# Joined and reordered stack transfers, latent keys lifted two chunks ahead, and a second bank for the experts' down products

## The edit

Stack loads take both halves of the heads in one transfer, so 6 transfers a stack instead of 12, and 2 instead of 4 for the masks ("open"). The keys and the mask of sequence 1 are loaded after the barrier, its queries between the store and the loads of the mask, and the flags of its keys ahead of the barrier. In the latent keys, ACT lifts chunk c + 2 at the end of step c and POOL subtracts the weights of step c - 1. In the experts, every second routed tile has its down product in `small_ps`.

```diff
--- before.py
+++ after.py
@@ -483,30 +483,42 @@
         @block.gpsimd
         def _(pool):
             cos = w["trig"][:, 0:1, :].to_broadcast([P, 2, T])
+
+            def low(c):
+                pool.wait_ge(wp_high, c + 1)
+                pool.tensor_tensor(wp[:, 1, piece(c)], raw[:, piece(c)], wp[:, 0, piece(c)].bitcast(F32), ALU.subtract).then_inc(wp_low, 1)
+
             for c in range(4):
                 pool.wait_ge(kv_ready, c + 1)
                 wait(pool, split_done, c - 1)
                 pool.tensor_tensor(rot[:, c % 2, :].rearrange("p (b t) -> p b t", b=2),
                                    kv[:, c % 2, :].rearrange("p (b t) -> p b t", b=2), cos, ALU.mult).then_inc(cos_done, 1)
-                pool.wait_ge(wp_high, c + 1)
-                pool.tensor_tensor(wp[:, 1, piece(c)], raw[:, piece(c)], wp[:, 0, piece(c)].bitcast(F32), ALU.subtract).then_inc(wp_low, 1)
+                if c:
+                    low(c - 1)
+            low(3)
 
         @block.scalar
         def _(act):
             act.wait_ge(small, 96)
             act.copy(wl[:, 0, :, :].rearrange("p k n -> p (k n)"), wl_raw[:, :]).then_inc(wl_split, 1)
-            for c in range(4):
+            def lift(c):
                 act.wait_ge(lat_done, c + 1)
                 if c >= 2:
                     act.wait_ge(val_done, c - 1)
                     act.wait_ge(rot_chain, 4 * (c - 2) + 3)
                 act.activation(kv[:, c % 2, :], lat_ps[c % 2][:, :], ACT.Identity, bias=bl[:, 0:1]).then_inc(kv_ready, 1)
-                act.wait_ge(wp_in, 16)
+
+            lift(0)
+            lift(1)
+            act.wait_ge(wp_in, 16)
+            for c in range(4):
                 act.copy(wp[:, 0, piece(c)], raw[:, piece(c)]).then_inc(wp_high, 1)
                 act.wait_ge(rot_chain, 4 * c + 3)
                 act.copy(w["krot"][:, 0, c * CH:(c + 1) * CH], rot[:, c % 2, :]).then_inc(khigh, 1)
                 act.wait_ge(val_done, c + 1)
                 act.copy(w["v32"][:, 2 * c:2 * c + 2, :], val_ps[c % 2][:, :].rearrange("p (b n) -> p b n", b=2)).then_inc(val_out, 1)
+                if c + 2 < 4:
+                    lift(c + 2)
 
         @block.vector
         def _(dve):
@@ -1005,6 +1017,10 @@
         def pair(b):
             return slice(b * 2 * D, (b + 1) * 2 * D)
 
+        def y_bank(i):
+
+            return small_ps if i >= NT and i % 2 else y_ps
+
         def row_out(eng, i):
 
             if i < NT:
@@ -1213,11 +1229,11 @@
                     if i >= ADDS:
                         row_out(act, i - ADDS)
                     if job[1] == "shared":
-                        act.copy(y[:, r, :], y_ps[:, 0:D]).then_inc(y_out, 1)
+                        act.copy(y[:, r, :], y_bank(i)[:, 0:D]).then_inc(y_out, 1)
                     else:
                         n = tile_number(i)
                         act.wait_ge(weight_ready, n + 1)
-                        act.activation(y[:, r, :], y_ps[:, 0:D], ACT.Copy, scale=weight[:, n % 8:n % 8 + 1]).then_inc(y_out, 1)
+                        act.activation(y[:, r, :], y_bank(i)[:, 0:D], ACT.Copy, scale=weight[:, n % 8:n % 8 + 1]).then_inc(y_out, 1)
                 if job := at(pos, LU):
                     i, r = job[0], job[0] % 2
                     act.wait_ge(up_done, i + 1)
@@ -1503,11 +1519,11 @@
                 if job := at(pos, LD):
                     i, r = job[0], job[0] % 2
                     pe.wait_ge(h_low, i + 1)
-                    wait(pe, y_out, i)
+                    wait(pe, y_out, i - 1 if i > NT else i)
                     e = NE if job[1] == "shared" else offsets.pop(i)
                     products = ((0, 0, down[0]), (0, 0, down[1]), (0, 1, down[0]), (1, 0, rest), (1, 1, rest))
                     for n, (k, part, w) in enumerate(products):
-                        mm = pe.matmul(y_ps[:, 0:D], ht[:, r, part, k * P:(k + 1) * P], w[:, ds(e * D, D)],
+                        mm = pe.matmul(y_bank(i)[:, 0:D], ht[:, r, part, k * P:(k + 1) * P], w[:, ds(e * D, D)],
                                        start=n == 0, stop=n == len(products) - 1)
                     mm.then_inc(down_done, 1)
                 for q in range(len(PARTS)):
@@ -1520,23 +1536,26 @@
 ODD = P // 2
 
 
-def load_stacks(sp, m, stack, of, half, n, done):
-
-    pairs = HALF // 2
-    hs = slice(half * pairs, (half + 1) * pairs)
+def load_stacks(sp, m, stack, of, n, done):
+
     for j, part in enumerate(((0, 1, 0), (0, 0, 1))[of]):
-        heads = m.io["qk_scratch"][of, part, half, :, ds(n * T, T)].rearrange("(h u d) t -> u d h t", h=pairs, u=2)
+        heads = m.io["qk_scratch"][of, part, :, :, ds(n * T, T)].rearrange("f (h u d) t -> u d (f h) t", u=2, d=HD)
         for u in range(2):
-            sp.dma_start(stack[ODD * u + j * HD:ODD * u + (j + 1) * HD, hs, :].bitcast(F32), heads[u]).then_inc(done, 16)
-
-
-def load_open(sp, m, stack, half, n, done):
-
-    pairs = HALF // 2
-    heads = m.io["open_scratch"][ds(n * HEADS1 + half * HALF, HALF), :, :].rearrange("(h u) k t -> u k h t", u=2)
+            sp.dma_start(stack[ODD * u + j * HD:ODD * u + (j + 1) * HD, :, :].bitcast(F32), heads[u]).then_inc(done, 16)
+
+
+def load_open(sp, m, stack, n, done):
+
+    heads = m.io["open_scratch"][ds(n * HEADS1, HEADS1), :, :].rearrange("(h u) k t -> u k h t", u=2)
     for u in range(2):
-        sp.dma_start(stack[ODD * u + 3 * HD:ODD * u + STACK, half * pairs:(half + 1) * pairs, :].bitcast(F32), heads[u]
-                     ).then_inc(done, 16)
+        sp.dma_start(stack[ODD * u + 3 * HD:ODD * u + STACK, :, :].bitcast(F32), heads[u]).then_inc(done, 16)
+
+
+def load_flags(sp, flags, stack, done):
+
+    for u in range(2):
+        sp.dma_start(stack[ODD * u + 3 * HD:ODD * u + STACK + 1, :, :].bitcast(F32),
+                     flags[:, :].bitcast(F32).rearrange("k (o t) -> k o t", o=1).to_broadcast([3, HALF, T])).then_inc(done, 16)
 
 
 def windowed_projections(nc, m, a):
@@ -1577,10 +1596,8 @@
         @block.sync
         def _(sp):
             sp.wait_ge(flags_ready, 1)
-            for u in range(2):
-                sp.dma_start(a["stacks"][1][ODD * u + 3 * HD:ODD * u + STACK + 1, :, :].bitcast(F32),
-                             flags[:, :].bitcast(F32).rearrange("k (o t) -> k o t", o=1).to_broadcast([3, HALF, T])
-                             ).then_inc(stacks_in, 16)
+            load_flags(sp, flags, a["stacks"][1], stacks_in)
+            load_flags(sp, flags, a["next_stacks"][1], stacks_in)
 
             def store(of, c):
                 sp.wait_ge(low, of * JOBS + 2 * c + 2)
@@ -1590,8 +1607,7 @@
 
             def load(of):
                 sp.wait_ge(stored[of][0], 64)
-                for half in range(2):
-                    load_stacks(sp, m, a["stacks"][of], of, half, 0, stacks_in)
+                load_stacks(sp, m, a["stacks"][of], of, 0, stacks_in)
 
             for c in range(NCH):
                 store(0, c)
@@ -1600,17 +1616,12 @@
             for c in range(1, NCH):
                 store(1, c)
             load(1)
-            for of in range(2):
-                for half in range(2):
-                    load_stacks(sp, m, a["next_stacks"][of], of, half, 1, a["ahead_in"])
             sp.wait_ge(ready, 4)
             sp.dma_start(m.io["open_scratch"], shut[:, :, :].bitcast(F32)).then_inc(open_stored, 16)
+            load_stacks(sp, m, a["next_stacks"][0], 0, 1, a["ahead_in"])
             sp.wait_ge(open_stored, 16)
-            for half in range(2):
-                load_open(sp, m, a["stacks"][0], half, 0, stacks_in)
-            for half in range(2):
-                load_open(sp, m, a["next_stacks"][0], half, 1, a["ahead_in"])
-            sp.wait_ge(stacks_in, 16 * 2 * (1 + 12 + 2))
+            load_open(sp, m, a["stacks"][0], 0, stacks_in)
+            sp.wait_ge(stacks_in, 16 * (4 + 12 + 2))
             for of in range(2):
                 sp.wait_ge(stored[of][1], 64)
 
@@ -1753,7 +1764,7 @@
     ZERO = 128.0
     JOBS = HEADS1 + 1
     RING = 3
-    LOADS = 28
+    LOADS = 14
     LST, LPV, LCOPY, LBACK, LNORM, LSUM = 11, 12, 13, 13, 14, 15
     FIRST = PAIRS + LSUM
     HXN, HTURN, HUP, HHID, HDOWN, HOUT, HADD = 0, 1, 2, 3, 5, 11, 12
@@ -1840,26 +1851,22 @@
 
         @block.sync
         def _(sp):
-            for r in range(1, RING):
-                for u in range(2):
-                    sp.dma_start(ks[r][ODD * u + 3 * HD:ODD * u + STACK + 1, :, :].bitcast(F32),
-                                 flags[:, :].bitcast(F32).rearrange("k (o t) -> k o t", o=1).to_broadcast([3, HALF, T])
-                                 ).then_inc(flags_in, 16)
-
             def load(n):
                 r = n % RING
                 if n >= RING:
                     sp.wait_ge(st_done[0], (n - RING + 1) * PAIRS)
-                for half in range(2):
-                    for of, stack in ((0, qs[r]), (1, ks[r])):
-                        load_stacks(sp, m, stack, of, half, n, stack_in[r])
```

(12 more changed lines are left out.)

## The program it belongs to

```python
def _L0_attn_ref(x, W_latent, b_latent, W_d, b_d, W_proj, b_proj):      # 16 heads, x is 8 x 256 x 256
    kv = x @ W_latent + b_latent                                        # one latent of 128 for all heads
    q = (x @ W_d + b_d).reshape(B, T, N_HEAD, LCOMP).transpose(0, 2, 1, 3)
    q_rot = _apply_rope(q)
    k_rot = _apply_rope(kv)
    att = jnp.einsum('bhtd,bsd->bhts', q_rot, k_rot) * scale
    att = jax.nn.softmax(jnp.where(causal[None, None], att, -jnp.inf), axis=-1)
    y = jnp.einsum('bhts,bsd->bhtd', att, kv)
    return y.transpose(0, 2, 1, 3).reshape(B, T, N_HEAD * LCOMP) @ W_proj + b_proj

def _L0_ffn_ref(x, gate_w, gate_b, w1_shared, ...):                     # 16 experts, top 4, hidden 176
    scores = _sigmoid(jnp.einsum('ed,btd->bte', gate_w, x)) + gate_b
    weights, indices = jax.lax.top_k(scores, TOP_K)
    weights = weights / weights.sum(-1, keepdims=True)
    shared_out = jax.nn.silu(x @ w1_shared) * (x @ w3_shared) @ w2_shared
    h3 = jax.nn.silu(jnp.einsum('btd,edc->btec', x, w1_routed) * jnp.einsum('btd,edc->btec', x, w3_routed))
    experts_out = jnp.einsum('btec,ecd->bted', h3, w2_routed)
    return shared_out + jnp.einsum('bted,bte->btd', experts_out, router_probs)

def _L1_attn_ref(hidden_states, Wq, bq, Wk, bk, Wv, bv):                # 16 heads of 16
    q, k, v = (_split_heads(hidden_states @ W + b) for W, b in ...)
    ctx = _local_attention(q, k, v)        # blocks of 128 queries, windows of 256 keys
    ...                                    # 64 query rows a head (first, last, 62 of largest norm) see all keys
    return ctx.at[bn, bh, idx].set(g_ctx).transpose(0, 2, 1, 3).reshape(n, t, h * d)

def _L1_ffn_ref(x, wq_gate, s_gate, wq_up, s_up, wq_down, s_down):      # integer weights, hidden 704
    return _qlinear(jax.nn.silu(_qlinear(x, wq_gate, s_gate)) * _qlinear(x, wq_up, s_up), wq_down, s_down)

x = x + _layernorm(_L0_attn_ref(_layernorm(x), ...))
x = x + _layernorm(_L0_ffn_ref(_layernorm(x), ...))
x = x + _layernorm(_L1_attn_ref(_layernorm(x), ...))
x = x + _layernorm(_L1_ffn_ref(_layernorm(x), ...))
```

## Baseline

| what | value |
|---|---|
| median of 3 runs | 1249.69 us |
| the profiled execution | 1239.41 us, span 1238.1 us |
| busy: PE, DVE, ACT, POOL | 964.7, 916.0, 711.9, 668.9 us |
| granted TensorE clock, mean | 0.889 of full speed |
| latent keys | about 30 to 62 us |
| experts' tiles | about 605 to 856 us |
| last projections stored | SyncE issues the last store at 941.87 us, the first stack load behind it at 943.01 us |
| heads | first product at 965.98 us, PE idle 22.8 us before it |
| codes | 2304 KB, issued at 984.22 us; the row of lowest values is issued at 984.62 us |

### Its profile

The page is one execution under the profiler, slowest core; times in us unless marked ns, Lnnn a source line. Parts: engine busy times, 40 slices in busy tenths (PEclk is TensorE's granted clock), DMA queues, the critical chain, the costliest instruction groups (busy, mean ns, idle before and its releaser), DMA issues. The chain is left out here.

```text
span 1238.1 us, 24056 instructions
## 1 busy us (share of the span) xinstructions
PE 964.7 (78%) x6890; PEld 844.3 (68%) x6890; DVE 916.0 (74%) x2733; ACT 711.9 (58%) x1932; POOL 668.9 (54%) x644
## 2 busy tenths in 40 slices
PE   2379999999999994674778998795294488888974
PEld 1269999999999984563667887684174346666653
DVE  4789999999999985698555767773645477877543
ACT  5357777777777764564455766573441067666552
POOL 5567777777777754276687666675410002333342
PEclk9799999999999995766799999997587579999797
DMA  6098000000000007222566767565156421221000
GB/s 229 0 277 227 1 0 0 0 0 0 0 0 0 0 2 295 84 88 98 135 131 124 116 127 134 97 105 101 59 184 183 146 64 56 66 67 45 28 9 17
DMA packets 83374, 102.06 MB, mean 82 GB/s; under 512 B 9925, under 2 KB 73176, under 8 KB 82904
## 3 DMA queue, kind: packets, MB, share of 16 engines
q1 hardware_dynamic: 66680, 80.00, 20.8%
q0 software_dynamic: 16608, 21.01, 10.1%
HBM read 51.47 MB, written 49.22 MB: 81 GB/s over the span
## 5 line engine op out<-in xcount | busy, mean ns | idle before, releaser
L1143 POOL DMA_INDIRECT sums<-y,token_ids x94 | 146.4, 1557 | 69.9 <-ACT y L1220 45.4
L740 POOL TENSOR_TENSOR probs<-probs,inv 128x256 f32<-128x256 f32 (+1 forms) x128 | 126.0, 1003 | 100.3 <-DVE inv L768 100.3
L1439 PE MATMUL up_ps<-up_high_w,xt 128*128 (+1 forms) x440 | 143.8, 370 | 17.7 <-issue 10.6
L819 DVE TENSOR_TENSOR qpart<-qb,trig 64x512 f32<-64x512 f32 x128 | 136.1, 1064 | 7.2 <-ACT qb L686 4.3
L2093 DVE TENSOR_REDUCE wtop<-ws_ps 128x2 f32<-128x512 f32 x128 | 82.3, 685 | 44.6 <-PE ws_ps L1919 44.6
L724 ACT ACTIVATE probs<-probs,neg 128x128 f32<-128x128 f32 (+1 forms) x256 | 113.9, 460 | 2.3 <-DVE neg L789 2.3
L1439 PEld LDWEIGHTS up_ps<-up_high_w,xt 128*128 128x128 f32 x440 | 87.1, 205 | 34.8 <-issue 33.3
L292 POOL TENSOR_TENSOR r_rstd<-r_ve,minus_half 128x2 f32<-128x2 f32 x24 | 17.7, 736 | 158.5 <-DVE r_ve L280 158.5
L695 ACT CAST qr<-qsum 128x512 fp32r<-128x512 f32 x64 | 39.8, 622 | 106.7 <-DVE qsum L775 106.7
L1919 PE MATMUL ws_ps<-k_stack,q_stack 50*128 50x256 f32 x256 | 62.8, 363 | 41.4 <-PEq L1547 22.8
L1510 PE MATMUL y_ps<-down_high_w,ht 128*128 (+1 forms) x220 | 71.6, 345 | 26.7 <-ACT y L1220 14.4
(11 more groups left out here) (251 smaller groups left out, 3522.6 us busy)
## 6 DMA issues: line engine op xcount, KB each, us to landing
sorted<-blank SPq DMA_DIRECT2D x2, 6227.5 KB, 26.2
shared_space<-sorted SPq DMA_DIRECT2D x94, 132.5 KB
qk_scratch<-wqk SPq DMA_DIRECT2D x16, 512.0 KB, 3.7
q_stack<-qk_scratch SPq DMA_DIRECT2D x96, 64.0 KB
k_stack<-qk_scratch SPq DMA_DIRECT2D x96, 64.0 KB
up_raw<-in_up SPq DMA_DIRECT2D x8, 704.0 KB, 10.2
sums<-blank SPq DMA_DIRECT2D x2, 1152.0 KB, 27.1
codes<-in_codes SPq DMA_DIRECT2D x1, 2304.0 KB, 9.1
```

The lines of the kernel that those rows point to most:

```text
L740: ins = pool.tensor_tensor(probs[:, j % 4, :, cols], probs[:, j % 4, :, cols], inv[:, j % 4, t:4:2].rearrange("p (u o) -> p u o", o=1).to_ ...
L819: ins = dve.tensor_tensor(qpart[a:a + 64, :].rearrange("p (u t) -> p u t", u=2), qb[z:z + 64, r, :].rearrange("p (u t) -> p u t", u=2), w[ ...
L1143: pool.indirect_dma_start(m.io["sums"][q][j % 2], bass.IndirectOffsetOnAxis(ids[:, tile_number(i) % 8:tile_number(i) % 8 + 1], 0), y[:, i ...
L1439: mm = pe.matmul(out, xt[:, r, part, kt * P:(kt + 1) * P], weights(of, kt), start=kt == 0 and (part, of) == (0, 0), stop=last and kt == KT ...
```

## On the chip

Change in run time: -0.52%.

The changed kernel took 1238.32 us (median of 20 runs, 1225.97 to 1245.87); the kernel before, run again beside it, took 1243.32 us (median of 20, 1238.03 to 1251.78). The ratio is 0.9948, with a 95% interval of 0.9926 to 0.9969: faster by about 6.5 us (0.0052 x 1243.32; 3.9 to 9.2 by the interval). The ratio is taken over the fast runs alone (17 of the changed kernel's 20), so it is not that of the two medians. The profiled execution took 1238.29 us.

The account below looks back on a forecast made before the run. The prediction took SyncE's issues to bound the heads' start, a queue the first turned scores, bank and scatter-add waits the experts, and DVE/POOL exclusion the latent keys. 10 + 3 + 6 + 2 = 21 us, 1250 to 1229, range 1214 to 1243.

Parts of the forecast that it names:

- 10 at the heads' start: Between windowed projections and heads: faster stack-load issues and the next keys moved away start the heads near 956, not 966.
- the forecast 13 us: Around the heads' start: 10 us from an earlier start and 3 from a shorter queue ahead of the row of lowest values.
- the issue and not the data is the limit: Stack loads before the heads: 0.47 us per 64 KB issue makes about 140 GB/s, half of what the queue moves elsewhere.
- faster issues: Stack loads before the heads: 6 issues of 128 KB, one at 0.5 to 0.6 us, replace 12 taking 5.58 us.
- the next keys leaving the stretch: Before the heads: the second sequence's key loads leave this stretch altogether, part of the 10 us saved.
- The forecast's own terms of that start: From 943 us: keys 3.3, mask store 0.4, next queries 3.3, masks 1, landing 2 to 3; heads start near 956.
- the last of them: Before the heads' start: landing of the loads, put at 2 to 3 us.
- The 3 us for a shorter queue: First turned scores: PE waits 8.6 us for the row behind next loads and codes; a shorter queue saves 3.
- The experts' 6 us: Experts' tiles: a second bank hides only bursts, saving 6 of PE's 14.4 us wait for ACT to empty one bank.
- The latent keys' 2 us: Latent keys: two chunks in flight fill idle gaps, but DVE's and POOL's work still excludes one another; 2 us saved.
- The way to slower that the prediction named: Double-row transfers issue twice as long, second sequence's keys come late, adds bind experts: about 1256 us; slower by over 1%, 0.04.

## Afterwards

### Why the prediction was wrong in size

The prediction forecast 21 us of gain (10 at the heads' start, 3 at the row of lowest values behind it, 6 in the experts, 2 in the latent keys) and 1229 us. The kernel took 1238.32 us. That lies in the stated range of 1214 to 1243, but it is only 6.5 us less than the 1243.32 beside it (ratio 0.9948, 0.9926 to 0.9969). The forecast was counted from 1250; from 1243.32 the same 21 us would have given 1222.

**The main cause of the measured outcome lies around the heads' start: fewer bytes stand ahead of the barrier, which gives 7.7 us, and more than half of that is lost again in the queue ahead of one small row, so that 3.1 us are left.** The first scores came 7.7 us earlier (58.3 instead of 66.0 us after the first query-key projection). The first turned scores, which need the row of lowest values, came only 3.1 us earlier (89.9 instead of 93.0). With the next stack loads and the codes issued behind that row, the first turned scores came at 79.0 and the ratio fell to 0.9881, 8.3 us below the changed kernel's. So about the forecast 13 us could be had in this stage (93.0 to 79.0), but by the order in the queue and not by the joining.

**The failed step is "the issue and not the data is the limit".** The prediction read that 64 KB every 0.47 us make 140 GB/s, half of what the queue moves elsewhere, and took the rest as room. The issues did set the pace before, but the data had no room beyond it. With transfers joined and the old order kept, SyncE was done with its issues 7.7 us earlier, the data still moved at 131 GB/s, the store of the mask, which has to be in memory before SyncE can load it back, landed after 12.2 us instead of 2.2, and the first scores came at 68.1 instead of 66.0. The joining gained nothing. The order alone, with the old halves, gave the whole earlier start (57.8), because 768 KB of the second sequence's keys then stand behind the barrier: 768 KB at 142 GB/s are an estimated 5.5 us. The rest is likely the wait for the mask's store, 2.2 us before, which the second sequence's queries now fill; this wasn't tested apart. That the forecast of the start came near, 7.7 for 10, is luck: of its two reasons, faster issues and the next keys leaving the stretch, only the second gave anything.

The forecast's own terms of that start don't meet its result: 3.3, 0.4, 3.3, 1 and 2 to 3 us from 943 make 953 to 954 and not 956. And the last of them was too small. From the last load of the mask to the first scores 5.5 us passed instead of 2 to 3, and SyncE waited another 2.3 us for the mask's store, which the sum left out: both stood behind stack data in the queue.

**The 3 us for a shorter queue had the wrong sign.** Those 768 KB were moved to the very queue that the row of lowest values stands in. Before, 1.5 MB of stack data were issued between the barrier and the row, and afterwards 2.3 MB, in a shorter time than they move in. From the first scores to the first turned scores it took 31.6 us instead of 27.0, and PE's wait rose from 8.6 to 13.1 us. With the codes (2304 KB) issued behind the row it took 25.6 us, with the next stack loads behind it too 18.6.

Why the data are slow isn't settled; the likeliest reason is that each of these transfers writes only 16 partitions. With the same bytes and packets sent to 48 partitions a transfer, they moved at 200 to 209 GB/s instead of 128, the full pace of the issues, and the first turned scores came at 80.9. That edit also read other rows of the scratch, so the cause isn't proven. The Trainium skill, page "SBUF — State Buffer", section "Door 1: The DMA port swizzle", measures 104 GB/s for a transfer of 1 MiB into partitions 0 to 15, against 328 into all 128, since 16 partitions lie behind 4 of 16 ports. The runs agree in direction: 128 to 142 GB/s here, where transfers to two groups of 16 partitions take turns, and up to 406 GB/s for the codes, which go to all 128.

**The experts' 6 us came as nothing.** The prediction took half of PE's 14.4 us of waits for the one bank. With the second bank alone the ratio was 1.0 (0.9973 to 1.0028); PE waited 17.0 us for DVE's hidden rows instead, and the last scatter-add came no sooner (376.4 us after the first up product, 375.0 before). The bank reads as one of several nearly equal links of a ring in which PE, ACT and DVE hand every tile on: DVE's wait for ACT's lift rose from 43.8 to 57.9 us as PE's fell. Which link is the tightest wasn't isolated.

**The latent keys' 2 us were 1.2** (30.3 us instead of 31.5 with that order alone), and for the reason given: DVE's add still took 2.78 us over POOL's subtraction of 2.84 and ended 0.55 us after it, and took 0.69 us where POOL was idle. This is what the Trainium skill says on the page "SBUF — State Buffer", section "SBUF: two separate sides", of the port pair that the two engines share: an exclusive lock, not a split of the bandwidth. The trace agrees, 0.69 against 2.78 us, the add ending just behind the subtraction.

The gains of the latent keys and of the heads' start add up to 1.2 + 3.1 = 4.3 us in the two traces, within the measured 3.9 to 9.2. That sum is itself good to about 2 us: with the old transfers the first turned scores came at 93.0, 92.3 and 92.2 us in three kernels, with the new order at 89.9, 91.2 and 89.6 in three more. Put in alone, the second bank gave a ratio of 1.0, the latent order 0.9996 and the new transfers 1.0002, each with about 0.3% of uncertainty, so these ratios neither confirm nor refute the sum: whether the parts together give a little more than one by one stays open. The way to slower that the prediction named didn't come: an issue took 0.47 to 0.52 us for 128 KB, 0.47 for 64, and PE never waited for the second sequence's keys.

### What to carry to other kernels

When an engine issues transfers back to back and the rate looks low, compare it with the rate of the same kind of transfer in a queue that is full, not with another kind's: here the data moved at 142 GB/s behind the slower issues and at 131 with a full queue, and removing the first showed only the second. Before moving a transfer past a barrier, look for the small transfer behind it that something waits for; issue that one first, here worth some 8 us (3 to 14 by the intervals). And a wait of PE in a ring of engines says nothing of a gain until the next link's slack is known: 14.4 us of it turned into 17.0 of another.

### What the runs showed of the hardware

The DMA share says little of what is left: 142 GB/s at a share of 0.55 and 131 at 1.06 were moved with the same kind of transfer, in halves and joined. The share of the first looked like room for as much again, and there was none.

TensorE's clock in the last stage differs from execution to execution, and the stage's length goes with it. From the first turned scores to the end, where the kernels do nearly the same work, 245.1 us went with a mean granted clock of 0.89, 249.1 with 0.86, and 255.1 and 253.1 with 0.84. That is up to 10 us, more than the whole effect measured here. The kernel with the second bank alone and the one before, first 40 us of that stretch, by windows:

```profile
993.70:1033.70 40.00, 34.60 (x266) 20.99 (x268) 26.98 (x60) 24.45 (x46) 3.05 (x5) 0.67 0.15 43
```

```profile
993.00:1033.00 40.00, 35.11 (x314) 21.97 (x316) 30.98 (x70) 27.78 (x55) 4.52 (x7) 0.81 0.19 54
```

PE stood idle for some 23 us ahead of the heads in both, and the clock was at 0.50, its lower level of 1.2 GHz, from the heads' start to the first turned scores; it came back later in the one than in the other, for no reason that these two traces show.
